# Narrow attentions: another split of the small transfers over two queues in the first layer, and another order of one TensorE step in the third

### What does this kernel compute?

```python
def _L0_attn_ref(x, Wq, bq, Wk, bk, Wv, bv, Wo, bo):
    q = (einsum('bld,ed->ble', x, Wq) + bq).reshape(b, l, 16, 8).transpose(0, 2, 1, 3)
    k = ...   # the same with Wk, bk
    v = ...   # the same with Wv, bv
    scores = einsum('bhqd,bhkd->bhqk', q, k) / sqrt(8) + _alibi_bias_causal(l)[None]
    attn = softmax(scores, axis=-1)
    out = einsum('bhqk,bhkd->bhqd', attn, v).transpose(0, 2, 1, 3).reshape(b, l, d)
    return einsum('bld,ed->ble', out, Wo) + bo

def _L2_attn_ref(x, Wq, Wk, Wv, Wo):
    def proj(W):
        return (x @ W).reshape(B, N, 16, 16).transpose(0, 2, 1, 3)
    q, k, v = proj(Wq), proj(Wk), proj(Wv)      # real and imaginary halves of 8
    scores = einsum('bhnd,bhmd->bhnm', q, k) / sqrt(8), then causal
    probs = softmax(scores, axis=-1)
    out = einsum('bhnm,bhmd->bhnd', probs, v).transpose(0, 2, 1, 3).reshape(B, N, 2 * C)
    return out @ Wo
```

### Which lines change?

In l0a ScalarE's queue issues the load of the key side (kz) in slot 1, and no longer the loads of the sums and of O nor the store of the reciprocals. SyncE issues those: the store of the reciprocals at the head of slot 1, ahead of the query loads, and the sums and O of batch i - 2 in slot 3, after the load of the reciprocals. VectorE takes the reciprocals in slot 1 instead of slot 0. In both attentions the key loads count on a semaphore of their own, for which every near step waits as well. In l2a the order of TensorE's slot 1 becomes near, far, scores_t 0, scores_t 1, project_out, weigh_v, scores_t 2; its transfers stay on their queues.

```diff
--- before.py
+++ after.py
@@ -1745,10 +1745,10 @@
         if NC == 1:
             d_q, d_k = ([nc.dram_tensor(f"{layer}_d{n}{b}", (P, 3, SEQ), FP32, kind="Internal").ap() for b in range(2)]
                         for n in "qk")
-            STORES, LOADS = 4, HT + 1
+            STORES, LOADS, K_LOADS = 4, HT, 1
         else:
             d_qk = [nc.dram_tensor(f"{layer}_dqk{b}", (2, 2, NC * P, SEQ), FP32, kind="Internal").ap() for b in range(2)]
-            STORES, LOADS = 2, 3 * HT + 3
+            STORES, LOADS, K_LOADS = 2, 3 * HT, 3
         d_inv = [nc.dram_tensor(f"{layer}_dinv{b}", (P, 32), FP32, kind="Internal").ap() for b in range(2)]
 
         s_near = k.bank("s_near")
...
@@ -1821,6 +1821,7 @@
             def scores_near(n):
                 i, g = n // 4, n % 4
                 hold(pe, qk_loaded, 16 * LOADS * (i + 1))
+                hold(pe, k_loaded, 16 * K_LOADS * (i + 1))
                 hold(pe, near_top, n)
                 nc.tensor.matmul(s_near[:, :], c.ident_b[:, :], c.mask_q[:, :, :], start=True, stop=True,
                                  skip_group_check=True)
@@ -1912,18 +1913,24 @@
                 i, s, m = n // 4, n % 4, n - LAG
                 if live_quad(n) and s == 1:
                     scores_near(n)
+                if live_quad(n) and s == 1 and NC == 2:
+                    scores_far(n)
                 if live_quad(m):
                     scores_t(m, 0)
                 if live_quad(n) and s != 1:
                     scores_near(n)
                 if live_quad(m) and s != 1:
                     scores_t(m, 1)
-                if live_quad(n):
+                if live_quad(n) and (s != 1 or NC == 1):
                     scores_far(n)
+                if s == 1 and live_batch(i - 4) and NC == 2:
+                    project_out(i - 4)
                 if live_quad(m) and s == 1:
                     scores_t(m, 1)
-                if s == 1 and live_batch(i - 4):
+                if s == 1 and live_batch(i - 4) and NC == 1:
                     project_out(i - 4)
+                if live_quad(m - 1) and s == 1 and NC == 2:
+                    weigh_v(m - 1)
                 if live_quad(m):
                     scores_t(m, 2)
                 if s == 2 and live_batch(i + 2):
@@ -1931,7 +1938,7 @@
                         project_qk(i + 2, part)
                 if s == 3 and live_batch(i + 2):
                     project_v(i + 2)
-                if live_quad(m - 1):
+                if live_quad(m - 1) and (s != 1 or NC == 1):
                     weigh_v(m - 1)
                 if s == 3 and live_batch(i):
                     turn_tops(i)
@@ -1983,6 +1990,13 @@
                 hold(act, inv_loaded, 64 * (i - 1))
                 hold(act, inv_stored, 16 * i)
                 nc.scalar.dma_start(d_inv[i % 2], inv[i % 2][:, :]).then_inc(inv_stored, 16)
+
+            def load_k(j):
+                hold(act, qk_stored, 16 * STORES * (j + 1))
+                hold(act, st_done, 12 * (j - QZ + 1))
+                hold(act, k_loaded, 16 * K_LOADS * j)
+                nc.scalar.dma_start(kz[j % QZ][0:BODY, :, :].bitcast(FP32),
+                                    d_k[j % 2].rearrange("(t r) v x -> (r v) t x", r=32)).then_inc(k_loaded, 16)
 
             def load_sums(i):
                 hold(act, o_ready, 2 * (i + 1))
@@ -2016,17 +2030,19 @@
                     round_qk(i + 2, 0)
                 if live_quad(m):
                     exponent(m, 1)
-                if s == 1 and live_batch(i - 3):
+                if s == 1 and live_batch(i - 3) and NC == 2:
                     load_o(i - 3, (0, 1))
                 if s == 3 and NC == 2 and live_batch(i + 2):
                     round_qk(i + 2, 1)
                 if live_quad(m):
                     exponent(m, 2)
-                if s == 2 and live_batch(i - 2):
+                if s == 1 and live_batch(i + 1) and NC == 1:
+                    load_k(i + 1)
+                if s == 2 and live_batch(i - 2) and NC == 2:
                     load_sums(i - 2)
-                if s == 1 and live_batch(i - 3):
+                if s == 1 and live_batch(i - 3) and NC == 2:
                     load_o(i - 3, (2, 3))
-                if s == 0 and live_batch(i - 3):
+                if s == 0 and live_batch(i - 3) and NC == 2:
                     store_inv(i - 3)
 
         @block.vector
@@ -2099,7 +2115,7 @@
                     spread_tops(i - 1)
                 if live_quad(n):
                     top_near(n)
-                if s == 0 and live_batch(i - 3):
+                if s == 2 - NC and live_batch(i - 3):
                     invert(i - 3)
                 if s == 2 and live_batch(i - 4):
                     add_out(i - 4)
@@ -2142,6 +2158,7 @@
             def store_qk(j):
                 hold(sp, high_ready, NC * (j + 1))
                 hold(sp, qk_loaded, 16 * LOADS * (j - 1))
+                hold(sp, k_loaded, 16 * K_LOADS * (j - 1))
                 hold(sp, qk_stored, 16 * STORES * j)
                 high, low = qk[j % 2][:, 0].bitcast(FP32), qk[j % 2][:, 1].bitcast(FP32)
                 if NC == 1:
@@ -2157,11 +2174,11 @@
                         sp.dma_start(d_qk[j % 2][part].rearrange("q (n p) x -> p (q n) x", p=P),
                                      rows.rearrange("p q n x -> p (q n) x")).then_inc(qk_stored, 16)
 
-            def load_qk(j):
+            def load_q(j):
                 hold(sp, qk_stored, 16 * STORES * (j + 1))
                 hold(sp, st_done, 12 * (j - QZ + 1))
                 hold(sp, qk_loaded, 16 * LOADS * j)
-                q_side, k_side = qz[j % QZ][:, :, :].bitcast(FP32), kz[j % QZ][:, :, :].bitcast(FP32)
+                q_side = qz[j % QZ][:, :, :].bitcast(FP32)
                 for h in range(HT):
                     first = h * 3 * D
                     if NC == 1:
@@ -2172,13 +2189,35 @@
                             sp.dma_start(q_side[first + copy:first + 3 * D:3, h:16:HT, :],
                                          d_qk[j % 2][part, 0].rearrange("(t h d) x -> h d t x", h=HT, d=D)[h])\
                                 .then_inc(qk_loaded, 16)
-                if NC == 1:
-                    sp.dma_start(k_side[0:BODY, :, :],
-                                 d_k[j % 2].rearrange("(t r) v x -> (r v) t x", r=32)).then_inc(qk_loaded, 16)
-                else:
-                    for copy, part in enumerate((0, 1, 0)):
-                        sp.dma_start(k_side[copy:BODY:3, :, :],
-                                     d_qk[j % 2][part, 1].rearrange("(t r) x -> r t x", r=32)).then_inc(qk_loaded, 16)
+
+            def load_k(j):
+                hold(sp, qk_stored, 16 * STORES * (j + 1))
+                hold(sp, st_done, 12 * (j - QZ + 1))
+                hold(sp, k_loaded, 16 * K_LOADS * j)
+                for copy, part in enumerate((0, 1, 0)):
+                    sp.dma_start(kz[j % QZ][copy:BODY:3, :, :].bitcast(FP32),
+                                 d_qk[j % 2][part, 1].rearrange("(t r) x -> r t x", r=32)).then_inc(k_loaded, 16)
+
+            def load_sums(i):
+                hold(sp, o_ready, 2 * (i + 1))
+                hold(sp, inv_ready, i - 1)
+                hold(sp, sums_loaded, 16 * i)
+                rows = o_raw[i % 2][:, :, :].rearrange("p g t -> p (g t)")
+                sp.dma_start(sums[i % 2][:, :], rows[D:P:32, :]).then_inc(sums_loaded, 16)
+
+            def load_o(i):
+                hold(sp, o_ready, 2 * (i + 1))
+                hold(sp, on_ready, i - 1)
+                hold(sp, oc_loaded, 64 * i)
+                rows = o_raw[i % 2][:, :, :].rearrange("p g t -> p (g t)")
+                for h in range(4):
+                    sp.dma_start(o_c[i % 2][h * 4 * D:(h + 1) * 4 * D, 0, :], rows[32 * h:32 * h + D, :]).then_inc(oc_loaded, 16)
+
+            def store_inv(i):
+                hold(sp, inv_ready, i + 1)
+                hold(sp, inv_loaded, 64 * (i - 1))
+                hold(sp, inv_stored, 16 * i)
+                sp.dma_start(d_inv[i % 2], inv[i % 2][:, :]).then_inc(inv_stored, 16)
 
             def load_inv(i):
                 hold(sp, inv_stored, 16 * (i + 1))
@@ -2194,10 +2233,17 @@
                 i, s = n // 4, n % 4
                 if s == 0 and live_batch(i + 1):
                     store_qk(i + 1)
+                if s == 1 and live_batch(i - 3) and NC == 1:
+                    store_inv(i - 3)
                 if s == 1 and live_batch(i + 1):
-                    load_qk(i + 1)
+                    load_q(i + 1)
+                if s == 1 and live_batch(i + 1) and NC == 2:
+                    load_k(i + 1)
                 if s == 3 and live_batch(i - 3):
                     load_inv(i - 3)
+                if s == 3 and live_batch(i - 2) and NC == 1:
+                    load_sums(i - 2)
+                    load_o(i - 2)
 
 
 class Constants:
```

(4 more changed lines are left out.)

### What does the profiler show before the change?

One profiled execution on the slowest core, in us unless ns is written; L12 is line 12 of the kernel. 1 busy time (PEld: TensorE's weight loads), 2 busy tenths in 40 slices (PEclk: granted clock), 3 DMA queues, 4 the chain that ended last, 5 costly groups with the idle time before them and its releaser, 6 DMA issues. The chain is left out here.

```text
span 4370.1 us, 83699 instructions
## 1 busy us (share of the span) xinstructions
PE 3945.5 (90%) x29915; PEld 3021.6 (69%) x30073; DVE 2538.8 (58%) x4316; ACT 2401.6 (55%) x5300; POOL 1230.8 (28%) x1307
## 2 busy tenths in 40 slices
PE   5999976999999999968799995999979999999968
PEld 4766643777777777734677773788858888888844
DVE  4666554555555555543566664545445777777756
ACT  3555544666666666655355554554544555555534
POOL 2322200433334333400233330000004555555500
PEclk9999987999999999989899997999988999999989
DMA  4444300000000000000688871000000000000000
GB/s 132 127 127 124 94 7 29 1 2 1 1 2 1 1 1 1 1 10 11 169 196 195 198 173 42 1 1 1 1 22 1 1 1 2 1 2 1 1 6 39
DMA packets 201335, 188.84 MB, mean 43 GB/s; under 512 B 37641, under 2 KB 196952, under 8 KB 200298
## 3 DMA queue, kind: packets, MB, share of 16 engines
q1 hardware_dynamic: 164704, 163.64, 13.8%
q10 hardware_dynamic: 36240, 19.94, 2.3%
HBM read 104.71 MB, written 63.96 MB: 39 GB/s over the span
## 5 line engine op out<-in xcount | busy, mean ns | idle before, releaser
L445 ACT ACTIVATE l1a_probs<-l1a_scores,l1a_top 128x128 f32<-128x128 f32 (+1 forms) x1024 | 423.9, 428 | 6.0 <-DVE l1a_top L488 5.9
L1946 ACT ACTIVATE l2a_pt<-l2a_s_t 128x512 f32<-128x512 f32 x384 | 224.3, 606 | 238.9 <-PE l2a_s_t L1815 224.2
L541 POOL TENSOR_TENSOR l1a_probs<-l1a_probs,l1a_inv 128x256 f32<-128x256 f32 x256 | 157.2, 614 | 683.2 <-DVE l1a_inv L494 683.2
L1946 ACT ACTIVATE l0a_pt<-l0a_s_t 128x512 f32<-128x512 f32 x384 | 226.9, 602 | 209.3 <-PE l0a_s_t L1815 154.6
L437 ACT ACTIVATE l1a_qk<-l1a_b_p 128x512 f32<-128x512 f32 x256 | 153.0, 598 | 304.5 <-PE l1a_b_p L356 304.5
L1574 POOL TENSOR_TENSOR l3a_raw<-l3a_raw,l3a_rms 128x1024 f32<-128x1024 f32 x64 | 184.8, 2906 | 390.1 <-DVE l3a_rms L1457 390.1
L543 POOL TENSOR_TENSOR l1a_probs<-l1a_probs,l1a_inv 128x512 f32<-128x512 f32 x256 | 266.7, 1042 | 0.0
L2128 POOL TENSOR_SCALAR_AFFINE_SELECT l2a_pt<-l2a_pt 128x512 f32<-128x512 f32 x256 | 164.1, 641 | 349.7 <-ACT l2a_pt L1946 349.4
L1569 POOL TENSOR_TENSOR l3a_sq<-l3a_raw 128x1024 f32<-128x1024 f32 x128 | 239.7, 1893 | 5.7 <-ACT l3a_raw L1382 5.7
L389 PE MATMUL l1a_scores<-l1a_qk 64*128 64x128 f32 (+1 forms) x2048 | 237.8, 351 | 0.0
L404 PE MATMUL l1a_b_o<-l1a_probs_t,l1a_vb 128*64 128x256 f32 (+1 forms) x2048 | 223.0, 338 | 4.0 <-DVE l1a_ot L507 3.4
(11 more groups left out here) (366 smaller groups left out, 10421.6 us busy)
## 6 DMA issues: line engine op xcount, KB each, us to landing
l2a_dqk<-l2a_qk SPq DMA_DIRECT2D x64, 512.0 KB, 4.0
l2a_qz<-l2a_dqk SPq DMA_DIRECT2D x192, 128.0 KB, 3.9
l2a_kz<-l2a_dqk SPq DMA_DIRECT2D x96, 256.0 KB, 5.5
l0a_qz<-l0a_dq SPq DMA_DIRECT2D x128, 96.0 KB
l0a_kz<-l0a_dk SPq DMA_DIRECT2D x32, 384.0 KB
l0a_dq<-l0a_qk SPq DMA_DIRECT2D x32, 256.0 KB, 2.2
l0a_dk<-l0a_qk SPq DMA_DIRECT2D x32, 256.0 KB, 2.5
l2a_o_c<-l2a_o_raw ACTq DMA_DIRECT2D x128, 64.0 KB, 4.0
```

The costliest lines, as they stand in the source:

```text
L445: last = nc.scalar.activation(probs[n % KEPT][:, hh, cols], scores[n % 2][:, hh * BANK + cols.start:hh * BANK + cols.stop], ACT.Exp, bias= ...
L541: nc.gpsimd.tensor_tensor(kept[:, :, 0:HALF], kept[:, :, 0:HALF], scale[:, 0, :].unsqueeze(2).to_broadcast([P, 2, HALF]), ALU.mult)
L1946: nc.scalar.activation(pt[m % PT][:, u, :, :], s_t[n % 2][:, :].rearrange("p (h t) -> p h t", h=4), ACT.Exp, scale=a.scale).then_inc(exp_r ...
```

### How long did it take before?

| what | value |
|---|---|
| median of 3 runs | 4372.15 us (4370.5 to 4373.39) |
| profiled execution, its own time | 4371.88 us |
| its span | 4370.1 us |
| granted TensorE clock, mean | 0.957 |
| TensorE busy | 3945.5 us (90%) |
| VectorE busy | 2538.8 us (58%) |
| ScalarE busy | 2401.6 us (55%) |
| GpSimd busy | 1230.8 us (28%) |
| transposed scores of l0a on TensorE | from 64.8 to 546.5 us |
| transposed scores of l2a on TensorE | from 2119.6 to 2638.9 us |

### What did the forecast say?

The prediction took TensorE to bound both attentions. A gain of 9.5 us in the first layer and 5 us in the third, together 14.5 us, took 4372 to about 4358 us, with a range of 4343 to 4370 us.

### What happened to the run time?

The kernel needs nearly the same time, 0.27% less.

The changed kernel takes 4361.8 us (median of 12 runs, 4351.9 to 4364.7) where the kernel before takes 4372.6 us in the same series: a ratio of 0.9973 with a 95% interval of 0.9964 to 0.9982, faster by 0.27%, or 10.9 us. The profiled execution took 4355.3 us, 6 us under that median, so its span flatters the change a little.

What follows compares the result with a forecast made beforehand.

Steps and rivals of the forecast that it cites:

- What bounds the kernel: Both attentions: TensorE bounds, busy 318.78 of 330 us (first layer) and 344.74 of 360 (third); ScalarE matters where TensorE waits.
- That only TensorE's gaps could be had: Both attentions: only TensorE's idle gaps can be gained, 11.2 us in the first layer's stretch and 15.3 in the third's.
- The first layer's size: First layer: 6.0 us at scores_t plus a third of 7.8 at weigh_v, 12.5 us in 32 batches; three quarters, 9.5 us.
- the far step hide the transfer of the maxima: Third layer, scores_t 0: moving the far step ahead covers 5.6 us of matmul waits in some 22 batches, 8 us in 32.
- ScalarE's late exponentials: Third layer: late exponentials (4.5 us) meet a shorter stretch of TensorE work, so 2 us is taken off the gain.
- The rival that was named (SyncE comes late with queries and keys): First layer's near step: late loads cost 1 us in each of 32 batches, giving 4399 us; slower overall had chance 0.08.
- The other one that was named, that gaps only move from one step to the next: Whole kernel: gaps only move between steps, so time stays near 4368 us; within 0.2% had chance 0.22.
- The extra semaphore wait in each near step: Third layer: the added semaphore wait in each near step was put at 1 us, taken off the gain.

### Why was the prediction near in total and wrong in its parts?

**The main cause.** The kernel got faster because ScalarE was rid of the four transfers that gather O in the first layer. Each kept it busy with issuing for 0.68 us (median), between exponentials that TensorE waits for. With them gone a steady batch of that attention takes 14.77 us in place of 15.29 (the mean from the 4th to the 30th turning of the maxima, the transpose that TensorE makes once a batch). With the gathering put back on ScalarE, beside the key load that it has since the change, the batch takes 15.78 us and the kernel 4392.0 us. With only the first layer's part of the change the kernel takes 4350.3 us, 20.9 us less than before. With only the third layer's new TensorE order it takes 4380.8 us, 9.6 us more, so the full change keeps 10.9 us.

**The total.** The forecast was 4358 us within 4343 to 4370, and the time is 4361.8 us. That it lies so near is luck, since two errors cancelled: the first layer was put at 9.5 us and gave 20.9, the third was put at a gain of 5 us and lost 9.6. What was forecast as 14.5 us of gain came out as 10.9.

**What bounds the kernel: right.** The prediction had TensorE bound both attentions and ScalarE matter only where TensorE waits for it. In the third layer the batch moved with one such place in all nine kernels measured: the exponential of scores_t 0 in slot 2 began between 8.16 and 9.16 us behind the turning of the maxima, and the batch took 7.69 to 7.81 us more than that (15.95 to 16.96 us). In the first layer the same exponential began at 8.64 us before and at 7.52 after, 1.12 us sooner, but the batch gained only 0.52 us, as by then no matmul of scores_t waited for it any more.

**That only TensorE's gaps could be had: too narrow.** In the first layer's 26 steady batches TensorE's matmuls were busy 384.44 of 398 us. The gaps were 13.6 us and the batches got 13.6 us shorter, although 6.1 us of gaps remained: some half of the gain was inside what counts as busy, which fell to 377.86 us for the same work. The Trainium skill, "Perfetto Trace Analysis", "Identifying the Most-Contended Engine", calls matmul busy share a poor measure of headroom, as pipelined matmuls hide it, and wants the share of weight loads (and the arithmetic done) looked at instead. The trace agrees about the matmul share: it read 97% and 6.6 us of it could still be had; the weight-load share was 70% (277.91 of 398 us).

**The first layer's size: the step that was mis-sized.** The prediction added the matmuls' wait for exponentials and a third of the weight loads' wait at weigh_v, took three quarters of the sum, and had 9.5 us; with only the first layer's part of the change the kernel gained 20.9 us. The weigh_v wait did not move at all: 9.2 us in 26 batches before and after. The matmul wait went as a whole, 7.4 us to none. The row that comes nearest to the size was not used: the wait of the weight loads of scores_t with no named releaser ("issue"), 22.2 us before and 10.3 after. Those 11.9 us are 0.46 us a batch, and the batch lost 0.52. With the gathering put back that row read 34.9 us, 0.95 us a batch more than after, and the batch was 1.01 us longer. The 0.52 us a batch are 16.6 us in 32 batches. Some of the rest lies at the end of the attention, from the last turning of the maxima to the next layer norm, first before and then after (length, busy us of PE, PEld, DVE, ACT and POOL, granted clock, DMA share, GB/s):

```profile
531.50:563.10 31.60, 18.86 (x122) 8.53 (x123) 4.44 (x12) 10.23 (x19) 5.26 (x9) 0.69 0.15 29
```

```profile
513.80:542.80 29.00, 14.15 (x122) 7.07 (x123) 4.79 (x12) 10.16 (x19) 5.32 (x9) 0.83 0.15 28
```

The same 122 matmuls took less time at a higher granted clock. This end took 31.6 us at 0.69 in both profiles with the old transfers, and 28.6 to 29.4 us at 0.79 to 0.85 in all seven others. With the gathering put back on ScalarE it was 29.4 us at 0.80, so most of these 2.7 us do not come from the gathering; what they come from was not tested.

**The third layer: the step that failed.** The prediction had the far step hide the transfer of the maxima, and it did: 7.2 us of waiting in 26 batches fell to 0.2. It then took off 2 us for ScalarE's late exponentials, and this was the error: in 26 batches TensorE's matmuls waited 4.5 us for them before and 8.4 us after. The change moves more than the far step. It also puts project_out ahead of scores_t 1 and weigh_v ahead of scores_t 2. ScalarE, which still issues two gathering transfers behind each of two exponentials here, then gets scores_t 1 half a microsecond later (its exponential began 6.16 us behind the turning of the maxima in place of 5.69), and everything behind it slips: the first exponential of slot 2 began at 9.02 us in place of 8.75. In the timeline of one batch of the changed kernel:

```profile
2380.53 0.60 ACT L1953 ACTIVATE l2a_pt<-l2a_s_t 128x512 f32<-128x512 f32 x1 [0.51 <-PE l2a_s_t L1815]
2380.61 1.25 ACTq L2015 DMA_DIRECT2D l2a_o_c<-l2a_o_raw  x2
...
2381.91 0.60 ACT L1953 ACTIVATE l2a_pt<-l2a_s_t 128x512 f32<-128x512 f32 x1 [0.79 <-PE l2a_s_t L1815]
2382.01 1.20 ACTq L2015 DMA_DIRECT2D l2a_o_c<-l2a_o_raw  x2
...
2383.31 0.60 ACT L1953 ACTIVATE l2a_pt<-l2a_s_t 128x512 f32<-128x512 f32 x1 [0.80 <-DMA l2a_o_c<-l2a_o_raw]
...
2384.05 0.47 PE L1815 MATMUL l2a_s_t<-l2a_qz,l2a_kz 97*128 97x256 f32 x2 [0.22 <-ACT l2a_pt L1953]
```

ScalarE waits for scores_t 1 (0.51 us), issues for 1.25 us, does the next exponential, issues for 1.20 us, and TensorE waits for the last exponential at 2384.05. With the far step ahead but project_out and weigh_v in their old places, the steady batch took 15.95 us in place of 16.72, and the kernel 4339.6 us, 0.66% under the kernel before. With project_out alone back in its place the batch took 16.63 us, with weigh_v alone back 16.96 us, so either of the two moves is enough to hold the exponentials. For the far step moved ahead the forecast had 8 us. Moved alone, it took 0.61 us off the batch (16.56 to 15.95), 19 us in 32 batches, but the whole kernel is only 8 us below the one with the first layer's part alone (0.9934 and 0.9953 of the time before). Some 5 us of that difference stand in its first layer, whose batch was 14.93 us in its profile in place of 14.77, with six waits for late maxima; the rest stays open.

**The rival that was named (SyncE comes late with queries and keys): it did not happen.** The near step's waits for query and key loads in 26 batches fell from 5.8 us (5.0 and 0.8) to 1.4, and with the key load on SyncE as well the kernel took 4360.9 us, the same. The rival that was not named, ScalarE starved by the order of TensorE's steps, is what cost time. The other one that was named, that gaps only move from one step to the next, came true in the third layer alone: the matmuls' wait for the maxima went (7.2 to 0.2 us), and at scores_t the matmuls' wait for ScalarE grew from 4.5 to 8.4 us and the weight loads' wait without a named releaser from 15.8 to 27.4.

**The extra semaphore wait in each near step: small, and below the 1 us forecast.** It was counted in the third layer, where the near step's weight loads waited 5.2 us in 26 batches both before and after. In the first layer their waits, loads and "issue" together, went from 9.6 to 10.3 us.

**What the gain is not.** It is not bandwidth. The Trainium skill, "DMA: Bandwidth & Descriptors", "Issuing engines are not separate DMA queues", says that starting transfers from several engines saves only the sequencer's time to start them, usually small beside the transfer. This case agrees with the first half: the transfers move the same bytes (188.84 MB in both pages), and 4 x 0.68 us of issuing in each batch left ScalarE. Small or not beside the transfer, it counted here, since it stood between operations on which TensorE waited in every batch (26 waits in 26 batches, 7.4 us).

### What carries over to other kernels?

A transfer's issue takes time on the engine that makes it: look at what stands directly behind it in that engine's program, and whether the bounding engine waits for that. When steps of the bounding engine are reordered to hide one wait, ask for each step moved ahead which step it overtakes and which other engine waits for that one, and move only the step that does the hiding. Size a gap by the weight loads' wait as well as by the matmuls', and measure the batch itself from one fixed step to the same step of the next.

### What did the runs show of the hardware that was not expected?

The issue of one gathering transfer held ScalarE's next operation for about as long as it ran: 0.68 us each in the first layer (32 KB), 0.61 us each in the third (1.23 us for two, 64 KB each), but 0.32 us for the key load of 384 KB, which comes from DRAM and not from SBUF. The time does not follow the size. The issue also ran beside the exponential ahead of it (issue at 309.87, exponential from 309.78 for 0.60 us): only what stuck out behind it was lost. What sets the length of an issue was not tested.
